# An LSTM scan whose TensorE program is a loop of 748 trips over one step

## What was changed

TensorE's program for the scan becomes one unrolled first step and a loop of 748 trips over one step. Since the loop's code is the same on each trip, its waits are for a fixed value: `hi_done` and `lo_done` now rise by one when the part is ready and are taken down by one with the second matmul of each half. Other engines can then no longer count on those two semaphores: GpSimd's `low` waits for the products of the following group (`prod_done`, which VectorE signals after the high part), its `keep` waits for `z_done` and `now_done`, and the last step's high and low parts, which nobody reads, are left out. The programs of VectorE, ScalarE and SyncE stay unrolled.

```diff
--- before.py
+++ after.py
@@ -2033,26 +2033,34 @@
 
         @block.tensor
         def _(pe):
-            pe.wait_ge(zeroed, 2)
-            for j in range(T):
+            def step(first):
                 for g in range(GROUPS):
                     d, own = members(g)
-                    if j:
-                        pe.wait_ge(hi_done[g], j)
+                    if not first:
+                        pe.wait_ge(hi_done[g], 1)
                     for s in range(PAIR):
                         for k in range(2):
                             for tile in range(4):
-                                nc.tensor.matmul(z_ps[g][32 * tile:32 * tile + 32, 0:GATE_COLS * 32], hi_alone(g, s, k),
-                                                 w_mv[:, d, own.start + s, k, tile, 1], start=(s == 0 and k == 0), stop=False)
-                    if j:
-                        pe.wait_ge(lo_done[g], j)
+                                mm = nc.tensor.matmul(z_ps[g][32 * tile:32 * tile + 32, 0:GATE_COLS * 32], hi_alone(g, s, k),
+                                                      w_mv[:, d, own.start + s, k, tile, 1], start=(s == 0 and k == 0), stop=False)
+                                if not first and (s, k, tile) == (0, 0, 1):
+                                    mm.then_inc(hi_done[g], -1)
+                    if not first:
+                        pe.wait_ge(lo_done[g], 1)
                     for s in range(PAIR):
                         for k in range(2):
                             for tile in range(4):
                                 mm = nc.tensor.matmul(z_ps[g][32 * tile:32 * tile + 32, 0:GATE_COLS * 32], lo_then_hi(g, s, k),
                                                       w_mv[:, d, own.start + s, k, tile, 0], start=False,
                                                       stop=(s == PAIR - 1 and k == 1))
+                                if not first and (s, k, tile) == (0, 0, 1):
+                                    mm.then_inc(lo_done[g], -1)
                     mm.then_inc(z_ready[g], 1)
+
+            pe.wait_ge(zeroed, 2)
+            step(True)
+            with nc.Fori(1, T, engines=[mybir.EngineType.PE]):
+                step(False)
 
         @block.gpsimd
         def _(pool):
@@ -2071,9 +2079,9 @@
                 pool.wait_ge(h_factors[g], 2 * j + 2)
                 nc.gpsimd.tensor_tensor(now(g, j), o, tc, ALU.mult).then_inc(now_done[g], 1)
 
-            def low(g, j):
+            def low(g, j, g1, j1):
+                pool.wait_ge(prod_done[g1], j1 + 1)
                 pool.wait_ge(now_done[g], j + 1)
-                pool.wait_ge(hi_done[g], j + 1)
                 nc.gpsimd.tensor_tensor(columns(g, 0), now(g, j), columns(g, 1), ALU.subtract).then_inc(lo_done[g], 1)
 
             def keep(i, d, row):
@@ -2090,8 +2098,8 @@
                 j1, g1 = divmod(n - 1, GROUPS)
                 if n >= 2:
                     history(g2, j2)
-                if n >= 2:
-                    low(g2, j2)
+                if n >= 2 and j2 < T - 1:
+                    low(g2, j2, g1, j1)
                 if n >= 1 and j1 + 2 < T:
                     pool.wait_ge(z_done[g1], j1 + 1)
                     put(g1, j1 + 2)
@@ -2100,10 +2108,12 @@
                     if i >= 1 and row < 4 * E:
                         if row == 0:
                             for g in range(GROUPS):
-                                pool.wait_ge(lo_done[g], KEEP * i)
+                                pool.wait_ge(z_done[g], KEEP * i + 1)
+                                pool.wait_ge(now_done[g], KEEP * i)
                         keep(i - 1, *divmod(row, 2 * E))
             for g in range(GROUPS):
-                pool.wait_ge(lo_done[g], T)
+                pool.wait_ge(z_done[g], T)
+                pool.wait_ge(now_done[g], T)
             for row in range(4 * E):
                 keep(T // KEEP - 1, *divmod(row, 2 * E))
             pool.wait_ge(kept, 4 * E * (T // KEEP))
```

## The program it belongs to

```python
def _lstm_dir(x, Wi, Wh, b):
    bsz = x.shape[0]
    h0 = jnp.zeros((bsz, Wh.shape[0]), x.dtype)

    def step(carry, xt):
        h, c = carry
        zg = xt @ Wi + h @ Wh + b
        i, f, g, o = jnp.split(zg, 4, axis=-1)
        c = jax.nn.sigmoid(f) * c + jax.nn.sigmoid(i) * jnp.tanh(g)
        h = jax.nn.sigmoid(o) * jnp.tanh(c)
        return ((h, c), h)
    _, hs = lax.scan(step, (h0, h0), jnp.swapaxes(x, 0, 1))
    return jnp.swapaxes(hs, 0, 1)
```

## Baseline

| | us |
|---|---|
| median of 3 executions | 4502.31 |
| lowest, highest | 4501.4, 4581.83 |
| the profiled execution, its own time | 4510.26 |
| span of its slowest core (core 4) | 4508.4 |
| PE busy | 3933.8 (87%), 103768 matmuls |
| PEld busy | 3208.8 (71%), 103768 weight loads |
| DVE busy | 3471.6 (77%) |
| ACT busy | 1659.2 (37%) |
| POOL busy | 1742.9 (39%) |

### Profiler output for the unedited kernel

One profiled execution on the slowest core, in us unless ns is written; L12 is line 12 of the kernel. 1 busy time (PEld: TensorE's weight loads), 2 busy tenths in 40 slices (PEclk: granted clock), 3 DMA queues, 4 the chain that ended last, 5 costly groups with the idle time before them and its releaser, 6 DMA issues. The chain is left out here.

```text
span 4508.4 us, 248448 instructions; the slowest of 8 cores (4452.4 to 4508.4 us)
## 1 busy us (share of the span) xinstructions
PE 3933.8 (87%) x103768; PEld 3208.8 (71%) x103768; DVE 3471.6 (77%) x19190; ACT 1659.2 (37%) x7046; POOL 1742.9 (39%) x9146
## 2 busy tenths in 40 slices
PE   3555799978899999999999999999999999998735
PEld 1233233338898999998989989899999988884413
DVE  3334677745299999999999999999999999993437
ACT  1322366647733333333333333333333333332315
POOL 0000000000055565556556655655565565550003
PEclk6777799989999999999999999999999999999866
DMA  2127443327400000000000000000000000002020
GB/s 54 34 90 156 73 70 62 61 60 251 146 17 14 12 12 16 16 12 12 19 12 12 12 16 16 12 12 16 15 12 12 19 13 12 11 5 76 12 73 12
DMA packets 146939, 176.65 MB, mean 39 GB/s; under 512 B 22026, under 2 KB 131730, under 8 KB 144786
## 3 DMA queue, kind: packets, MB, share of 16 engines
q1 hardware_dynamic: 144658, 152.37, 14.0%
q0 software_dynamic: 1152, 8.39, 0.6%
HBM read 103.05 MB, written 57.43 MB: 36 GB/s over the span
## 5 line engine op out<-in xcount | busy, mean ns | idle before, releaser
L2052 PE MATMUL lstm_z_ps<-lstm_w_mv,lstm_h_st 128*32 128x256 f16 x47936 | 1957.8, 273 | 98.4 <-issue 73.8
L2045 PE MATMUL lstm_z_ps<-lstm_w_mv,lstm_h_st 128*32 128x256 f16 x47936 | 1866.2, 273 | 6.0 <-DVE lstm_gates L2126 6.0
L2131 DVE STREAM_TRANSPOSE lstm_zt<-lstm_z_ps 128x256 f32<-128x256 f32 x2996 | 1347.7, 450 | 226.8 <-PE lstm_z_ps L2052 202.5
L2052 PEld LDWEIGHTS lstm_z_ps<-lstm_w_mv,lstm_h_st 128*32 128x32 f16 x47936 | 1319.1, 97 | 228.0 <-issue 182.3
L2117 ACT ACTIVATE lstm_gates<-lstm_z 128x16 f32<-128x16 f32 x2996 | 647.4, 216 | 1902.1 <-DVE lstm_z L2138 1902.1
L2045 PEld LDWEIGHTS lstm_z_ps<-lstm_w_mv,lstm_h_st 128*32 128x32 f16 x47936 | 1265.5, 96 | 56.5 <-DVE lstm_gates L2126 6.3
L2077 POOL TENSOR_TENSOR lstm_h_st<-lstm_hist,lstm_h_st 128x4 f16<-128x4 f32 x2996 | 655.4, 219 | 774.1 <-DVE lstm_h_st L2161 757.7
L2072 POOL TENSOR_TENSOR lstm_hist<-lstm_o_scaled,lstm_tc 128x4 f32<-128x4 f32 x2996 | 609.9, 204 | 383.1 <-issue 7.5
L2138 DVE TENSOR_REDUCE lstm_z<-lstm_zt 128x16 f32<-128x48 f32 x2996 | 646.0, 216 | 0.2
L2066 POOL COPY lstm_zt<-lstm_xw 128x16 f32<-128x16 f32 x2996 | 594.6, 199 | 108.4 <-DMA lstm_xw<-scratch_xw 108.2
L2121 ACT ACTIVATE lstm_tc<-lstm_gates 128x4 f32<-128x4 f32 x2996 | 565.5, 189 | 0.5 <-DVE lstm_gates L2149 0.5
(11 more groups left out here) (227 smaller groups left out, 2465.3 us busy)
## 6 DMA issues: line engine op xcount, KB each, us to landing
lstm_xw<-scratch_xw SPq DMA_DIRECT2D x60, 384.0 KB, 4.1
scratch_xw<-xw_x SPq DMA_DIRECT2D x24, 748.0 KB, 3.4
atte_q<-scratch_atte_q SPq DMA_DIRECT2D x96, 93.6 KB
atte_k<-scratch_atte_k SPq DMA_DIRECT2D x96, 93.6 KB
xw_raw<-in_wh POOLq DMA_DIRECT2D x8, 1024.0 KB, 10.3
scratch_xw<-xw_x SPq DMA_DIRECT2D x8, 752.0 KB, 6.9
scratch_atte_v<-attep_v SPq DMA_DIRECT2D x20, 256.0 KB, 8.1
atte_v<-scratch_atte_v SPq DMA_DIRECT2D x16, 320.0 KB
```

What stands on the lines that cost most here:

```text
L2045: nc.tensor.matmul(z_ps[g][32 * tile:32 * tile + 32, 0:GATE_COLS * 32], hi_alone(g, s, k), w_mv[:, d, own.start + s, k, tile, 1], start=(s ...
L2052: mm = nc.tensor.matmul(z_ps[g][32 * tile:32 * tile + 32, 0:GATE_COLS * 32], lo_then_hi(g, s, k), w_mv[:, d, own.start + s, k, tile, 0], s ...
L2131: nc.vector.transpose(zt[:, g, j % 2, :, 0:PARTS_IN * SLOT], z_ps[g][:, 0:GATE_COLS * 32]).then_inc(turned[g], 1)
```

## On the chip

The kernel now needs 3.8% less time.

| | before | after |
|---|---|---|
| undisturbed executions, us | 4497.92 to 4519.2 | 4332.0 to 4342.75 |
| ratio after / before, 95% interval | | 0.9621 [0.9601, 0.964] |
| the profiled execution, its own time | 4510.26 | 4337.54 |
| span of its slowest core | 4508.4 | 4335.7 |

The kernel is 3.8% faster; the profiled execution is 172.7 us shorter. In many executions of every kernel of this study the cores of one die ran about 1 to 4% longer at a lower granted clock; all comparisons here are between undisturbed executions, and where a profiled execution had such a die, its rows are taken from a core of the other.

The account below looks back on a forecast made before the run. In the LSTM scan TensorE was taken to be as full as VectorE, with a step floor of about 3.5 us. 4502 - 202 (instruction stream) + 52 (loop ends) = 4352 us, range 4285 to 4560.

Parts of the forecast that it names:

- the gap of 0.24 us: In the LSTM scan, TensorE's weight loads stop 0.24 us about once a step ("issue"), explained by the instruction queue's 811 packets.
- up to 202 us: Transposes' wait for the matmuls in the scan, 202.5 us over the kernel; the loop takes up to 202 us off the path.
- strongest rival: At each trip's taken branch, fetched blocks drop and are fetched again, TensorE idle: 5168 us; slower by over 2% given 0.30.
- The loop end: An addition, compare and branch each step on TensorE, taken as five instructions, 0.07 us: 748 x 0.07 = 52 us added.
- GpSimd's wait and the decrements: In the scan, GpSimd's low part waits for the products, some hundredths of a us, mostly absorbed; decrements on matmuls cost nothing.
- the 1.16 us: Time one instruction packet takes in the queue; one exposed per trip was the rival's cost, 748 x 1.16 us.

## Review

### Why the prediction was right, and where its terms were off

**What ended it.** The prediction said that the gap of 0.24 us about once a step in TensorE's weight loads is the arrival of the next block of its program, and that a loop that stays in the engine removes up to 202 us. That is the main cause of the 3.8%: TensorE no longer waits for blocks of its program. The transposes' wait for the matmuls fell from 202.5 to 30.0 us, 172.5 us less, where the profiled executions differ by 172.7 us; TensorE's instruction queue fell from 811 to 64 packets, one packet less for each of 747 steps. With the loop alone written out again, and all else of the change kept, the kernel took 4506.9 us, where the kernel before took 4501.8 to 4514.2 us.

Two details of that gap were wrong. Waits of the kernel before, then of the changed one, both from 1300 us to the scan's end (us in total, times, longest us):

```profile
DVE lstm_zt L2131 <- PE lstm_z_ps L2052: 188.4, 486, 1.9
PEld lstm_z_ps L2052 <- issue: 181.3, 457, 1.9
```

```profile
PEld lstm_z_ps L2053 <- POOL lstm_h_st L2085: 41.9, 173, 0.6
DVE lstm_zt L2141 <- PE lstm_z_ps L2053: 17.1, 96, 0.5
```

The weight loads stopped not once a step but 457 times in some 730 steps, and for 0.40 us on average, not 0.24 us. So for more than a third of the blocks the profile counts no wait. The time was right all the same, since the prediction took it from the transposes' row and not from 0.24 us times 748.

**The code stays.** The prediction had to assume that a backward branch doesn't bring the blocks in anew, and named as its strongest rival that it does, for 5168 us. With one step a trip (258 instructions, 16.5 KB) nothing was fetched in the loop, and with four steps a trip (66 KB) neither: 67 packets and 4339.6 us. With eleven steps (180 KB) the rival came true: 881 more packets, two stops of 3.29 and 2.72 us at the loop end, each with one packet of the instruction queue in it, and 4990.6 us. So TensorE keeps at least 66 KB of its program and less than 180 KB. The Trainium skill, Advanced Engine Details and Errata, section ISA Cache, gives 128 KB for TensorE, and the runs agree. It also says that there are only two lines of 16 KB; a body of 66 KB that is never fetched again differs from that, and the measurement decides. The Trainium skill, Runtime: NRT & Kernel Launch, section Instruction fetch mechanics, says that a taken branch to a target outside the current window of two pages forces a fetch of that page before execution goes on. The stops of the eleven-step loop agree; the four-step loop goes back over more than two pages with no packet, and there too the measurement decides.

**How much of the 202 us came back.** The prediction took the whole row of the transposes' waits, 202.5 us, as the stream's; 172.5 us came. The row counts each wait for the matmuls, whatever held these. Of the 30.0 us that remain, 12.9 us lie before 1300 us, where the scan starts and one wait took 7.1 us; the kernel before had 14.1 us there. The other 17.1 us lie behind it, and what the weight loads wait for there is GpSimd's low part, for 49.1 us in 176 waits over the whole scan; in the kernel before it was 36.3 us in 134 waits. Not taking these waits off the 202 us is the step that was missed, 30 us.

**The loop end.** The prediction put 0.07 us a step, 52 us in all, exposed. In the path it cost nothing: a step with a loop end takes 3.49 us, as an undisturbed step did before, and a quarter as many loop ends gives the same time. The estimate missed both the price and the overlap. With empty inner loops of one, two and four trips added to each step the kernel took 4442.4, 4726.3 and 5270.3 us, 0.36 to 0.38 us for each taken loop end, five times the 0.07 us; but the step's own one does not show. One more loop end that isn't taken and a plain branch added 0.14 us a step. That TensorE goes through the loop end while matmuls that it has already queued still run is the reading that fits these. The trace doesn't show additions and branches, so the lead itself, 0.37 us or more if the outer loop end costs what the inner ones do, is inferred and not shown; that the outer one is cheaper by itself is not excluded. The Trainium skill, Advanced Engine Details and Errata, section Control Flow Timing, gives about 108 ns for a compare-and-branch; with the addition to the register, a taken one measured over three times that here.

**The two errors partly cancelled.** The forecast of 4352 us charged 52 us too much for the loop end and 30 us too little for what remains, a net of 22 us too much: 4502 - 172 = 4330 us, where 4332 to 4343 us were measured. That the forecast came within 20 us is in part luck.

**GpSimd's wait and the decrements.** Held to be nearly free, and they were: the low part begins 0.65 us after the transpose, 0.66 us before, and the kernel with all of them and TensorE's loop written out took the time of before, 4506.9 us.

### What to carry to other kernels

Look for short idle times ended by "issue" on a saturated engine and set their number beside the packets of its instruction queue: if the idle times lie at block boundaries, 16 KB apart or a multiple of it (here they came at about six in ten), a loop on that engine alone can take them away, once its waits are made equal on each trip by semaphores that it takes down itself. Keep the body within what the engine holds: here 66 KB was as good as 16.5 KB, while 180 KB made the kernel 11% slower than no loop at all. Put as few loop ends as possible in the path, each may cost 0.37 us. One a step did not show here, most likely because matmuls were already queued; where there is no such margin, more steps in the body should help, which no run here tests.

### What was not expected of the hardware

A taken loop end (addition, compare-and-branch) on TensorE cost 0.364 to 0.380 us where it was exposed, and a loop end once a step cost nothing. Unrolled code did not pay for each block either: TensorE's weight loads stopped at about six blocks in ten, for 0.40 us on average. A loop whose body doesn't fit paid 7.1 us a trip, far more than the 1.16 us that one block spends in the queue: two stops of about 3 us, each with a single packet of 16 KB in the queue, and after them two microseconds with the granted clock at 0.50.
